# Boundary masks of a two-layer graph kernel: a PSUM bank of their own, maxima one step later, eight equal groups

### What does this kernel compute?

```python
h = jnp.maximum(_layernorm(x, axis=-1), 0.0)
x = x + max over neighbours of h            # _L0_gnn_ref: masked maximum by rows of adj
h = jnp.maximum(_layernorm(x, axis=-1), 0.0)
e_new = h @ W.T
e = leaky_relu(e_new @ a[:128] + (e_new @ a[128:]).T, 0.01)
e = jnp.where(adj > 0, e, -9e16)
x = x + relu(softmax(e, axis=-1) @ e_new)   # _L1_gnn_ref
```

### Which lines change?

`GROUPED` has eight groups of two pairs in place of ten of one or two. `BACK` puts the maxima of a pair four steps behind its keys (three before); they end a step later, and `LAST` grows to 24. `scan` has two buffers. The boundary masks go to a bank of their own, `cut_ps`, as 512 columns of one tile at a time, and the last 128 columns of a group's four tiles together; `cut_at` spreads them over the steps. The embeddings move to `list_ps`, the bank of the lists, with waits both ways. `row_ends` makes one instruction for a pair in place of four. In PE's and ACT's steps the order of the calls changes.

In the diff "..." stands for the buffer of the last group's gathered rows, widened to four tiles, and for the calls of `fill` and `row_ends` that fall away in `lists`.

```diff
@@ -35,13 +35,13 @@
 OFF = 0.375
 BASE = OFF * OFF
-GROUPED = (1, 1, 2, 2, 2, 2, 2, 2, 1, 1)
+GROUPED = (2, 2, 2, 2, 2, 2, 2, 2)
 GROUP_PAIRS = [list(range(sum(GROUPED[:g]), sum(GROUPED[:g + 1]))) for g in range(len(GROUPED))]
 GROUP_OF = [g for g, n in enumerate(GROUPED) for _ in range(n)]
-BACK = {2: [0], 3: [1], 15: [12], 16: [13], 17: [14], 18: [15], **{p + 3: [p] for p in range(2, 12)}}
+BACK = {3: [0], 4: [1], **{p + 4: [p] for p in range(2, 16)}}
 EARLY = 2
 SQ = 2
-LAST = 22
+LAST = 24
 C_ID, C_TRI, C_ROW1, C_IOTA, C_G = 0, P, 2 * P, 3 * P, 3 * P + EDGES
@@ -198,7 +198,7 @@
-        scan = sb("scan", [P, EDGES])
+        scan = sb("scan", [P, 2, EDGES])
...
@@ -248,8 +248,9 @@
         front_ps = ps("front_ps", 1024)
         key_ps = front_ps[:, 0:512]
-        emb_ps = front_ps[:, 512:1024]
+        cut_ps = front_ps[:, 512:1024]
         list_ps = ps("list_ps", 512)
+        emb_ps = list_ps
         gt_ps = ps("gt_ps", 1024)
         back_ps = ps("back_ps", 1024)
         seg_ps = ps("seg_ps", 512)
@@ -332,6 +333,29 @@
         def back(s):
             return BACK.get(s, [])
+        def cut_at(s, mid):
+
+
+            last = lambda k: next((g for g, pairs in enumerate(GROUP_PAIRS) if pairs[-1] == s - k), None)
+            g, before, two = last(0), last(1), last(2)
+            if not mid and g is not None:
+                return g, (span(g)[0],)
+            if before is not None:
+                t0, n = span(before)
+                if g is not None:
+                    tiles = tuple(range(t0 + 1, t0 + n))
+                else:
+                    tiles = (t0 + 1,) if mid else (t0 + 2,) if n == MOST else ()
+            elif mid and two is not None and span(two)[1] == MOST:
+                tiles = (span(two)[0] + 3,)
+            else:
+                tiles = ()
+            return None, tiles
+
+        def cuts_to(t):
+
+            return t + 1 + GROUP_OF[t // 2] + 1
+
         def place(t):
             g = GROUP_OF[t // 2]
@@ -499,11 +523,18 @@
                 wait(act, seg_made, p * 2 + u - 1)
                 act.activation(scanT[:, u, :, :].rearrange("p b d -> p (b d)"), back_ps[:, 0:EDGES], ACT.Copy).then_inc(back_saved, 1)
-            def save_cut(t):
-
-                act.wait_ge(cut_made, t + 1)
-                wait(act, scanned, t - 2 * MOST + 1)
-                act.activation(cut[:, t % (2 * MOST), :], back_ps[:, 0:EDGES], ACT.Copy).then_inc(cut_saved, 1)
+            def save_cut(which):
+                g, tiles = which
+                if g is not None:
+                    t0, n = span(g)
+                    at = t0 % (2 * MOST)
+                    act.wait_ge(cut_made, t0 + g + 1)
+                    wait(act, scanned, t0 + n - 2 * MOST)
+                    act.activation(cut[:, at:at + n, SHARE * P:EDGES], cut_ps[:, 0:n * P].rearrange("p (u e) -> p u e", u=n), ACT.Copy).then_inc(cut_saved, 1)
+                for t in tiles:
+                    act.wait_ge(cut_made, cuts_to(t))
+                    wait(act, scanned, t - 2 * MOST + 1)
+                    act.activation(cut[:, t % (2 * MOST), 0:SHARE * P], cut_ps[:, :], ACT.Copy).then_inc(cut_saved, 1)
             def normalise(r):
                 act.wait_ge(x1_stats, r + 1)
@@ -533,34 +564,24 @@
                 late = s < EARLY
                 ps, rs, es = back(s), back(s - 1), back(s - 2)
-                cuts = range(*(lambda t0, n: (t0, t0 + n))(*span(closes(s)))) if closes(s) is not None else ()
-                squares(((0, 0), (0, 1)), not late)
+                squares(((0, 0),), not late)
+                if es:
+                    save_turned(es[0])
+                squares(((0, 1),), not late)
+                if es:
+                    save_emb(es[0])
                 if ps:
                     save_scan(ps[0], 0)
-                if es:
-                    save_turned(es[0])
+                save_cut(cut_at(s, True))
                 squares(((1, 0),), not late)
+                if rs:
+                    normalise(rs[0])
                 if ps:
                     save_scan(ps[0], 1)
                 squares(((1, 1),), not late)
-                for p in ps[1:]:
-                    save_scan(p, 0)
-                    save_scan(p, 1)
-                if rs:
-                    normalise(rs[0])
                 squares(((0, 0), (0, 1)), late)
-                for t in cuts[:1]:
-                    save_cut(t)
-                if es:
-                    save_emb(es[0])
-                for t in cuts[1:]:
-                    save_cut(t)
+                save_cut(cut_at(s, False))
                 squares(((1, 0), (1, 1)), late)
-                for e in es[1:]:
-                    save_turned(e)
-                    save_emb(e)
-                for r in rs[1:]:
-                    normalise(r)
             for s in range(LAST):
                 step(s)
@@ -661,18 +682,16 @@
                 t = p * 2 + u
                 dve.wait_ge(gt_made, t + 1)
-                dve.wait_ge(cut_saved, t + 1)
-                wait(dve, back_made, t)
-                dve.tensor_tensor_scan(scan[:, :], cut[:, t % (2 * MOST), :], gt_ps[:, 0:EDGES], 0.0, ALU.add, ALU.max).then_inc(scanned, 1)
-
-            def row_ends(p, u, part):
-
-                lo, hi = ((0, 3), (3, BLOCKS))[part]
-                last = last_row[:, bass.ds(p * 2 + u, 1), lo:hi].rearrange("p a b -> p b a").broadcast_to([P, hi - lo, P])
+                dve.wait_ge(cut_saved, cuts_to(t))
+                wait(dve, back_made, t - 1)
+                dve.tensor_tensor_scan(scan[:, t % 2, :], cut[:, t % (2 * MOST), :], gt_ps[:, 0:EDGES], 0.0, ALU.add, ALU.max).then_inc(scanned, 1)
+
+            def row_ends(p):
+                last = last_row[:, p * 2:p * 2 + 2, :].rearrange("p u (b r) -> p (u b) r", r=1).broadcast_to([P, 2 * BLOCKS, P])
                 dve.wait_ge(lists_taken, GROUP_OF[p] + 1)
                 wait(dve, seg_made, (p - 1) * 2)
-                dve.tensor_tensor(S[:, p % 2, u, lo:hi, :], row1.rearrange("p (a r) -> p a r", a=1).broadcast_to([P, hi - lo, P]),
-                                  last, ALU.is_equal).then_inc(ends_made, 1)
+                dve.tensor_tensor(S[:, p % 2, :, :, :].rearrange("p u b r -> p (u b) r"),
+                                  row1.rearrange("p (a r) -> p a r", a=1).broadcast_to([P, 2 * BLOCKS, P]), last, ALU.is_equal).then_inc(ends_made, 1)
             def inverse_std(i):
                 dve.wait_ge(std1_made, i + 1)
@@ -722,8 +741,12 @@
                     link.need(m[1])
                     dve.sem_inc(keys_taken)
                     m = link.did(dve.max(top[:, at + 1, 8:16], keys2[:, 1, :]))
+                    if not ps and g is None:
+                        link.wait()
                 if ps:
                     scan_max(ps[0], 0)
+                for e in es:
+                    inverse_std(e)
                 if g is not None:
                     t0, n = span(g)
                     w = n * SLOTS
@@ -776,8 +799,6 @@
                     dve.sem_inc(counted)
                 for _ in more:
                     pass
-                for e in es:
-                    inverse_std(e)
                 if ps:
                     scan_max(ps[0], 1)
                 for p in ps[1:]:
@@ -789,7 +810,7 @@
                 take = slice(t0, t0 + n)
                 dve.wait_ge(start_made, g + 1)
-                wait(dve, cut_made, t0)
+                wait(dve, cut_made, t0 + g)
                 link = Chain(dve, c_span)
                 a = link.did(dve.tensor_tensor_scan(begin[:, 1:n], list_ps[:, 4:4 + n - 1], base[:, 1:n], 0.0, ALU.add, ALU.max))
@@ -811,13 +832,8 @@
                 g = closes(s)
-                ends = iter([(p, u, part) for p in back(s + 1)[:1] for u in range(2) for part in range(2)])
-
-                def fill():
-                    for p, u, part in itertools.islice(ends, 1):
-                        row_ends(p, u, part)
-
-                fill()
+                for p in back(s + 1):
+                    row_ends(p)
                 if g is not None:
                     t0, n = span(g)
                     dve.wait_ge(lists_made, g + 1)
...
@@ -864,10 +875,6 @@
             dve.wait_ge(cst_made, 3)
             def step(s):
-                for p in back(s)[1:]:
-                    for u in range(2):
-                        for part in range(2):
-                            row_ends(p, u, part)
                 read_keys(s)
                 if closes(s) is not None:
                     spans(closes(s))
@@ -1069,38 +1076,43 @@
                 ins.then_inc(gt_made, 1)
             def turn_back(i, u):
-                pe.wait_ge(scanned, i * 2 + u + 1)
+                t = i * 2 + u
+                pe.wait_ge(scanned, t + 1)
                 for b in range(BLOCKS):
-                    ins = pe.transpose(back_ps[:, b * P:(b + 1) * P], scan[:, b * P:(b + 1) * P], ident)
```

(76 more changed lines are left out.)

### What does the profiler show before the change?

How to read it: one execution, slowest core, us unless ns; L and a number is a source line. 1 busy time by engine, 2 the same in 40 slices (tenths; PEclk the granted TensorE clock), 3 DMA queues, 4 the chain that set the end, 5 groups by cost and what they waited for, 6 DMA issues and landing times.

```text
span 494.1 us, 8471 instructions
## 1 busy us (share of the span) xinstructions
PE 333.0 (67%) x2607; PEld 280.9 (57%) x2607; DVE 326.1 (66%) x1395; ACT 330.8 (67%) x503; POOL 266.3 (54%) x280
## 2 busy tenths in 40 slices
PE   0146677767978878698867763576667665767763
PEld 0134466556857767487666652465656564666653
DVE  4894666776887878878798752356555564656554
ACT  1977697795977889688332344477687677667662
POOL 0004440373737637374677603777777777777750
PEclk9987799999998999999887996589898899888898
DMA  8999999799897979977122201222222222222220
GB/s 305 367 394 424 411 342 414 270 357 411 303 392 286 367 268 376 384 282 165 49 59 66 60 22 43 56 60 63 66 64 67 63 66 65 65 65 63 62 60 17
DMA packets 30846, 95.37 MB, mean 193 GB/s; under 512 B 10768, under 2 KB 17040, under 8 KB 22608
## 3 DMA queue, kind: packets, MB, share of 16 engines
q1 hardware_dynamic: 21968, 76.64, 40.3%
q0 software_dynamic: 8832, 18.18, 14.2%
HBM read 88.47 MB, written 6.32 MB: 192 GB/s over the span
## 4 chain that ended last, share of the span: by engine, by line
POOL 27%; PE 26%; DVE 20%; issue 15%; ACT 7%; DMA 4%; DVEq 0%; POOLq 0%; SPq 0%
POOL G L440 27%; PE seg_ps L1084 6%; PE front_ps L1055 6%; DVE scan L666 3%; PE gt_ps L1068 3%; ACT cut L506 2%; PE back_ps L1074 2%; PE back_ps L1095 2%; DVE ge_s L804 2%; PE back_ps L1096 2%; DMA X<-in_x_dram 2%; ACT scanT L500 2%; ACT H L482 1%; DMA G<-h_rows,idx 1%; PE list_ps L1131 1%
## 5 line engine op out<-in xcount | busy, mean ns | idle before, releaser
L440 POOL DMA_INDIRECT G<-h_rows,idx x129 | 123.6, 958 | 145.9 <-DVE idx L846 109.3
L440 POOL DMA_INDIRECT G<-e_rows,idx x138 | 133.6, 968 | 63.2 <-issue 41.8
L470 ACT ACTIVATE mask<-adj_in,minus_off 128x2048 bf16<-128x2048 int32 x64 | 127.6, 1995 | 8.7 <-DMA adj_in<-in_adj_dram 8.6
L1055 PE MATMUL front_ps<-mask,code_w 128*128 128x256 bf16 x512 | 69.6, 296 | 0.0
L666 DVE TENSOR_TENSOR_SCAN scan<-cut,gt_ps 128x640 f32<-128x640 bf16 x32 | 47.5, 1484 | 29.6 <-PE gt_ps L1068 29.3
L1055 PEld LDWEIGHTS front_ps<-mask,code_w 128*128 128x128 bf16 x512 | 54.5, 106 | 10.1
L582 ACT ACTIVATE adj_in<-gt_ps 128x640 f32<-128x640 f32 x32 | 22.5, 703 | 51.7 <-PE gt_ps L1195 51.4
L500 ACT ACTIVATE scanT<-back_ps 128x640 f32<-128x640 f32 x32 | 22.3, 698 | 49.0 <-PE back_ps L1074 49.0
L1084 PE MATMUL seg_ps<-scanT,S 128*128 128x128 f32 x320 | 45.7, 293 | 9.0 <-ACT scanT L500 9.0
L1204 PE MATMUL seg_ps<-G,adj_in 128*128 128x128 f32 x320 | 47.9, 304 | 1.6 <-ACT adj_in L582 1.6
L1084 PEld LDWEIGHTS seg_ps<-scanT,S 128*128 128x128 f32 x320 | 40.4, 201 | 11.6 <-ACT scanT L500 11.4
(11 more groups left out here) (156 smaller groups left out, 727.7 us busy)
## 6 DMA issues: line engine op xcount, KB each, us to landing
adj_in<-in_adj_dram SPq DMA_DIRECT2D x64, 1024.0 KB, 7.9
G<-e_rows,idx POOLq DMA_INDIRECT x138, 2.5
e_rows<-EN SPq DMA_DIRECT2D x16, 130.0 KB, 3.4
G<-h_rows,idx POOLq DMA_INDIRECT x129, 5.1
X<-in_x_dram SPq DMA_DIRECT2D x4, 512.0 KB, 7.9
h_rows<-H SPq DMA_DIRECT2D x4, 512.0 KB, 7.5
out_dram<-O SPq DMA_DIRECT2D x32, 64.0 KB, 1.6
cst<-in_constants_dram SPq DMA_DIRECT2D x1, 996.5 KB, 6.7
```

What stands on the lines that cost most here:

```text
L440: pool.indirect_dma_start(out=rows(g, half)[:, b, 0:width], out_offset=None, in_=table, in_offset=bass.IndirectOffsetOnAxis(ap=idx[:, g, k ...
L470: act.activation(mask[:, i % 2, u, h * HALF:(h + 1) * HALF], adj_in[:, u, h * HALF:(h + 1) * HALF], ACT.Square, bias=minus_off[:, :], accu ...
L1055: pe.matmul(keys, code_w[:, k, :], mask[:, i % 2, u, k * GROUPS:(k + 1) * GROUPS], start=False, stop=False)
```

### What were the times without the change?

| | us |
|---|---|
| measured, median of 3 runs (lowest to highest) | 493.63 (492.0 to 500.45) |
| the profiled execution, its own time | 495.97 |
| span of the profiled execution | 494.1 |
| busy PE / DVE / ACT / POOL | 333.0 / 326.1 / 330.8 / 266.3 |
| mean granted clock of PE, share of full speed | 0.901 |
| last store of embeddings issued | about 300.6 |
| last gather of the second half landed | about 480.6 |

### Faster or slower?

Faster: a run takes 3.9% less time than it did.

The new kernel takes 475.4 us (473.2 to 477.73, 4 runs) against 493.37 us before (492.0 to 500.45, 4 runs, one more than in the table before): a ratio of 0.961, with a 95% interval of 0.9564 to 0.9655. The profiled execution took 473.2 us, the fastest of the four, and has a span of 471.4 us. The forecast was 481.5 us, range 471 to 492.

What follows compares the result with a forecast made beforehand. The prediction took DVE's wait for the turned tile to bound the gain (26.2 us a group at best), with DMA allowing little more. Sum: 493.6 - 11 - 1 + 1 - 2.5 = 480, taken as 481.5 us for new waits, range 471 to 492.

Steps and rivals of the forecast that it cites:

- Hand-over at each group's end, not work, is the excess.: First half, steady groups: 28.6 and 29.8 us with no engine full; PE and ACT pass one bank for four boundary masks.
- The masks' own bank and the spread take this off PE's path.: First half, group ends: masks in their own bank, spread over two steps, take about 4 us per group off PE.
- 26.2 us a group at best, 27.4 us likely, 11 us in all.: Steady groups of the first half: from 29.4 us to 27.4 expected, 2 us in each of five to six groups.
- the stated bound: Steady groups: DVE's wait for the turned tile, 3.2 us per group, bounds the gain, so 29.4 becomes 26.2 us at best.
- The start of the sum: Steady groups of the first half: the period before the change, taken as 29.4 us a group.
- the supposed floor: Steady groups: the DMA engines allow little more, 0.88 x 29.4 being 25.9 us a group.
- Start of the kernel, 1 us gained: Front of the kernel: one small group closes less, but loading bounds the stretch; 0 to 2 us gained, counted as 1.
- The tail loses 1 us: one closing less, about 5, and a step more.: End of first half: pair 14's own closing saves perhaps 5 us; maxima end a step (8.6 us) later, partly saved.
- Second half, 2.5 us less for two gathers.: Second half, a row of POOL gathers at 1.26 us each: 136 instead of 138, so 2.5 us less.
- New waits of the embeddings in the lists' bank.: First half: embeddings share the lists' bank, so a group's starts wait until they are saved; 480 was taken as 481.5 us.

### Why was the prediction right, and where its sum was off?

The main cause of the outcome: in the steady part of the first half VectorE (DVE) is busy 24.1 us a group of four tiles, before and after, and the change takes its waiting away. Three groups went from 88.3 to 75.3 us, 13.0 us less, and DVE's waits for the turned gathered tile (10.2 us) and for the lists (3.0 us) went from the trace in the same stretch. Over five groups that is 19.6 us of the 22.7 us by which the traced span fell; the medians fell by 18.0 us, as the two traced executions lie further apart than the medians.

- **"Hand-over at each group's end, not work, is the excess."** Right. Four masks passed between TensorE (PE) and ScalarE (ACT) through one bank held PE from 204.42 to 210.00 us, 5.6 us. With all masks of a group made one after the other again in the step that closes it, still in their own bank, the kernel took 506.3 us, slower than before the change, and DVE waited 12.7 us in three groups for turned tiles.
- **"The masks' own bank and the spread take this off PE's path."** Right, but only half of the condition. After the change PE turns the next tile 1.75 us after a group's first mask, not 5.58 us, so about the 4 us that were forecast left PE's path. With the masks put back into the shared bank alone the kernel took 501.2 us; with the maxima three steps behind again, and nothing else changed, it took 493.9 us. In each of the three kernels with one part undone, three groups last 88.2 to 88.9 us, the whole of the old time. The fourth step alone, added to the old kernel, made it 507.2 us against 496.2. The prediction counted the fourth step only as a cost in the tail. It is needed in the new order of calls: at three steps PE waits 9.4 us in three groups for gathered rows that haven't landed.
- **"26.2 us a group at best, 27.4 us likely, 11 us in all."** This is the step that was mis-sized. A group takes 25.1 us, below the stated bound, and the term measured 19.6 us between the two traces. The start of the sum, 29.4 us, was a little high (the five groups took 144.8 us, 29.0 each), so the miss in the gain is not due to it. The bound left DVE's wait for the lists in place (1.0 us a group), though the diff moves a 1.5 us comparison of row ends in front of it; with both waits taken off, 29.4 less 3.2 and 1.0, the bound would have been 25.2 us. With that move undone three groups took 79.5 us against 75.3. And it took 25.9 us of DMA time a group for a floor, from a share of 0.88. In the first two steady groups the DMA share is now 0.98 and 1.00 at 368 and 391 GB/s, where 0.87 and 0.89 went with 327 and 338; 25.1 us times those shares is 24.6 and 25.1 us, below the supposed floor. The loads aren't the new bound either: the group behind the last load takes 25.2 us at a DMA share of 0.21.
- **Start of the kernel, 1 us gained:** 0.7 us measured.
- **"The tail loses 1 us: one closing less, about 5, and a step more."** 5.7 us gained up to the last indices and 6.9 us lost behind them, so 1.2 us lost. That the sum fits is partly luck. With ten groups put back, the closing of pair 14 by itself (making its lists apart from pair 15's) costs 4.6 us and gives 3.1 us back behind it, which the forecast left out. And the later step with all that came with it costs about 4 us there, read from the two kernels with ten groups (39.4 against 35.6), not the 6 us that the sum implies; added alone to the old kernel it cost 9.2 us (44.8 against 35.6). The part behind is longer with eight groups because the last group's 17 gathers run one after the other from 242.35 us to the landing at 267.65 us.
- **"Second half, 2.5 us less for two gathers."** Right in kind: 3.6 us less in the two traces, and the five kernels with eight groups have second halves of 187.5 to 189.6 us, the three with ten 191.1 to 193.9 us. In the medians the two gathers can't be seen (ratio 0.963 with ten groups put back, 0.961 without).
- **"New waits of the embeddings in the lists' bank."** The allowance of 1.5 us wasn't needed: in three steady groups DVE's remaining waits are two of 0.7 us, neither for that bank.

By the Trainium skill, "Perfetto Trace Analysis", section "Optimization Strategy", the same gap repeating on the engine that should be saturated can mean too few buffers. The runs agree for the wait for the turned tile, which was up to 2.2 us long and came back in every group: it went with one more bank and one more step in flight, though not with either alone. The wait of 1.0 us for the lists went by other means, with the comparison of row ends moved in front of it.

What stays open: three quite different kernels with one part undone, and the old one with the fourth step, all take 88.2 to 88.9 us for three groups. Each shows other waits (gathers, mask exchange, starts of the lists). Why they end at the same figure was not found. The second buffer of `scan`, PE's turning of a tile one step ahead, and the order of calls in PE's and ACT's steps changed together with the rest and were not tried by themselves, so an undone part may cost more in this order than it would in one made for it.

### What carries over to other kernels?

Where no engine is full but the period is longer than the busiest engine's time, add up that engine's waits in one period: all of them together are the bound of a change in hand-over, not only the one that the change aims at. Don't add the worth of such parts one by one; here a bank, a spread and one more step in flight gave 13 us in three groups together, and with any one of the three undone all of it was gone. And an instruction that has slack is worth most just in front of a wait of its own engine.

### What did the runs show of the hardware?

PE's granted clock fell at group ends before the change. Windows of the kernel before at a group's end (columns: us, busy PE, PEld, DVE, ACT, POOL, granted clock, DMA share, GB/s):

```profile
205.00:207.00 2.00, 0.85 (x7) 0.31 (x4) 1.79 (x8) 1.54 (x4) 0.00 (x0) 1.00 1.02 422
207.00:209.00 2.00, 0.76 (x5) 0.35 (x6) 2.00 (x8) 1.09 (x2) 1.05 (x2) 0.82 0.92 372
209.00:210.00 1.00, 1.00 (x4) 0.44 (x5) 0.08 (x1) 0.00 (x0) 0.84 (x1) 0.50 0.57 220
...
212.00:214.00 2.00, 2.00 (x21) 1.87 (x20) 1.75 (x4) 2.00 (x3) 1.39 (x3) 1.00 0.20 51
```

PE is busy 0.85 and 0.76 us of 2 us while it exchanges masks, and then the granted clock is 0.50 of full speed, which is 1.2 GHz of 2.4, just when it starts the next pair; the mask matmul that takes 0.39 us takes 0.61 us. Of two neighbouring groups of the kernel before, the one with a mean clock of 1.00 took 28.60 us and the one with 0.94 took 29.80 us. In the new kernel the steady groups stay at 1.00, and the same work keeps PE busy 67.18 us for 674 matmuls over three groups, against 72.64 us for 672:

```profile
148.40:236.70 88.30, 72.64 (x672) 60.84 (x672) 72.49 (x282) 72.74 (x109) 49.28 (x51) 0.96 0.83 297
```

```profile
141.10:216.40 75.30, 67.18 (x674) 59.15 (x673) 72.35 (x265) 72.33 (x111) 53.17 (x51) 1.00 0.98 358
```

The clock's own part in the 13.0 us is small. This is the group of the kernel before that kept a clock of 1.00:

```profile
178.20:206.90 28.70, 23.44 (x224) 19.68 (x224) 24.12 (x96) 24.43 (x37) 16.45 (x17) 1.00 0.90 342
```

Three of these would take 86.1 us, so by this estimate about 2.2 of the 88.3 us go with the lower clock, and 10.8 of the 13.0 us would be gained at an equal clock. The kernel with the masks in the shared bank has such a group too, and it took 28.5 us at a clock of 1.00.
